# A state-space stage whose two layer norms take their sums in ScalarE passes with accumulation instead of VectorE's statistics

### Which function is being tuned?

```python
def _layernorm(x, axis=-1, eps=1e-05):
    m = jnp.mean(x, axis=axis, keepdims=True)
    v = jnp.var(x, axis=axis, keepdims=True)
    return (x - m) / jnp.sqrt(v + eps)

# _L0_attn_a_ref, the state-space block (d_inner 512, d_state 16, d_conv 4)
xz = x @ in_proj_w + in_proj_b
xc, z = jnp.split(xz, 2, axis=-1)
xc = silu(causal depthwise convolution of xc + conv_b)
dBu = xc @ x_proj_w + x_proj_b
delta_s, B, u = jnp.split(dBu, [d_state, 2 * d_state], axis=-1)
delta = jax.nn.softplus(delta_s @ dt_proj_w + dt_proj_b)
deltaA = jnp.exp(delta[..., None] * A)                      # A = -1 ... -16
deltaB_u = delta[..., None] * B[:, :, None, :] * u[..., None]
h = dA * h + dBu_                                           # over the 512 tokens
y = (h.sum(-1) + u * D) * jax.nn.silu(z)
return y @ out_proj_w + out_proj_b

# the whole
x = x + _L0_attn_a_ref(_layernorm(x), ...)      # state-space stage
x = x + _L0_ffn_ref(_layernorm(x), ...)         # its norm and routing are computed in the state-space stage too
x = x + _L0_attn_b_ref(_layernorm(x), ...)
x = x + _L0_ffn_ref(_layernorm(x), ...)
```

### What does the change do?

Both layer norms of the state-space stage get a new class of buffers, `SumNorm`. In place of VectorE's four `bn_stats` and four `bn_aggr`, the scaling by minus one and the addition of epsilon, ScalarE makes two passes over each of the four 128x256 tiles: `Copy` with scale -1/256 whose accumulated output is minus the mean, and `Square` with that as the bias, whose accumulated output is 256 times the variance. Each pass waits for the one before it and writes its elements into one of two bf16 spill buffers that nobody reads. GpSimd gets one instruction more for each norm, which scales the variance and adds epsilon. The places of many jobs in the turn, the order of the bank ring and the orders of the semaphore counts are changed on all engines; a turn has an unused place in the ring as before, and the other jobs are the same. The norms of the attention stage keep VectorE's statistics. The diff leaves out TensorE's part, in which 20-odd jobs move by one to four steps or change their order within one (the transposes of the routing's norm from steps 13 and 14 to 16 and 19, the output projection from 1, 7 and 8 to 1, 3, 5 and 7).

```diff
+class SumNorm:
+    def __init__(self, sb, sem, k, name):
+        self.k = k
+        self.spill = sb(name + "_spill", [P, 2, C], BF16)
+        self.away, self.var = sb(name + "_away", [P, NT]), sb(name + "_var", [P, NT])
+        self.veps, self.rstd, self.shift = (sb(name + n, [P, NT]) for n in ("_veps", "_rstd", "_shift"))
+        self.steps = Count(sem(name + "_steps"), 2 * NT)
+        self.powered = Count(sem(name + "_powered"), 2)
+        self.rstd_ready = Count(sem(name + "_rstd_ready"), 1)
+        self.ready = Count(sem(name + "_ready"), NT)
+def sum_means(act, n, x, row):
+    act.wait_ge(n.rstd_ready.sem, n.rstd_ready.at(row - 1, 1))
+    for j in range(NT):
+        act.wait_ge(n.steps.sem, n.steps.at(row, j - 1))
+        act.activation(n.spill[:, j % 2, :], x[:, j, :], ACT.Copy, scale=-1.0 / C,
+                       accum_out=n.away[:, j:j + 1]).then_inc(n.steps.sem, 1)
+def sum_squares(act, n, x, row):
+    for j in range(NT):
+        act.wait_ge(n.steps.sem, n.steps.at(row, NT + j - 1))
+        act.activation(n.spill[:, j % 2, :], x[:, j, :], ACT.Square, bias=n.away[:, j:j + 1], scale=1.0,
+                       accum_out=n.var[:, j:j + 1]).then_inc(n.steps.sem, 1)
+def sum_rstd(pool, n, row):
+    pool.wait_ge(n.steps.sem, n.steps.at(row, 2 * NT))
+    pool.wait_ge(n.ready.sem, n.ready.at(row - 1, NT))
+    pool.tensor_scalar(n.veps[:], n.var[:], 1.0 / C, EPS, ALU.mult, ALU.add).then_inc(n.powered.sem, 1)
+    pool.wait_ge(n.powered.sem, n.powered.at(row, 1))
+    pool.tensor_tensor(n.rstd[:], n.veps[:], n.k.minus_half[:], ALU.pow).then_inc(n.powered.sem, 1)
+    pool.wait_ge(n.powered.sem, n.powered.at(row, 2))
+    pool.tensor_tensor(n.shift[:], n.away[:], n.rstd[:], ALU.mult).then_inc(n.rstd_ready.sem, 1)
...
-        norm = PromptNorm(sb, sem, k, "norm")
+        norm = SumNorm(sb, sem, k, "norm")
...
 RING = 3
-RING_JOBS = ("G3", "Z0", "U2", "O0", "T0", "T1", "U3", "I0", "I1", "O1", "G0", "Z1", "I2", "I3", "S", "RT0", "RT1",
-             "DA0", "DA1", "DA2", "DA3", "G1", "RL", "U0", "Z2", "U1", "G2", "RP", "Z3", "-")
-MM_JOBS = ("G3", "Z0", "U2", "O0", "T0", "T1", "U3", "I0", "I1", "O1", "G0", "Z1", "I2", "I3", "RT0", "RT1", "S",
-           "DA0", "DA1", "DA2", "DA3", "G1", "RL", "U0", "Z2", "U1", "G2", "RP", "Z3")
-ACT_JOBS = ("U2", "T0", "T1", "U3", "RT0", "S", "RT1", "DA0", "DA1", "DA2", "DA3", "U0", "U1")
-DVE_JOBS = ("G3", "Z0", "O0", "I0", "I1", "O1", "G0", "Z1", "I2", "I3", "G1", "RL", "Z2", "G2", "RP", "Z3")
+RING_JOBS = ("Z0", "G3", "U2", "-", "O0", "T0", "U3", "T1", "I0", "I1", "O1", "G0", "I2", "I3", "Z1", "S",
+             "DA0", "RT0", "DA1", "DA2", "RT1", "DA3", "RL", "G1", "U0", "Z2", "U1", "G2", "RP", "Z3")
+MM_JOBS = ("Z0", "G3", "U2", "O0", "T0", "U3", "T1", "I0", "I1", "O1", "G0", "I2", "I3", "Z1", "S", "DA0",
+           "RT0", "DA1", "DA2", "RT1", "DA3", "RL", "G1", "U0", "Z2", "G2", "U1", "RP", "Z3")
+ACT_JOBS = ("U2", "T0", "T1", "U3", "S", "DA0", "DA1", "RT0", "DA2", "RT1", "DA3", "U0", "U1")
+DVE_JOBS = ("G3", "Z0", "O0", "I0", "O1", "I1", "G0", "Z1", "I2", "I3", "RL", "G1", "Z2", "RP", "G2", "Z3")
 TANH_JOBS = ("z3", "z0", "x0", "x1", "z1", "x2", "x3", "z2")
...
-        r = Router(sb, sem, k, 1, k.slots1, None, None, None, norm=PromptNorm)
+        r = Router(sb, sem, k, 1, k.slots1, None, None, None, norm=SumNorm)
...
-        def route_stats(dve, turn, row):
-            wait_taken(dve, turn, "O1")
-            prompt_stats(dve, r.norm, x1, row)
+        def route_means(act, turn, row):
+            wait_taken(act, turn, "O1")
+            sum_means(act, r.norm, x1, row)
+
+        def input_means(act, row):
+            act.wait_ge(x_ld.sem, x_ld.at(row, 16))
+            sum_means(act, norm, xt, row)
...
-                prompt_rstd(pool, norm, 0)
+                sum_rstd(pool, norm, 0)
                 shape_rest(pool, k)
                 def one_turn(turn, par):
                     for s in range(STEPS):
                         if has_main(turn):
                             input_step(pool, turn - 1, s)
-                        if s == 16 and has_late(turn):
-                            prompt_rstd(pool, r.norm, turn - 2)
-                        if s == 22 and has_first(turn + 1):
-                            prompt_rstd(pool, norm, turn + 1)
-                        if s == 26 and has_first(turn):
-                            softplus(pool, turn, par, 0)
-                        if s == 30 and has_first(turn):
-                            softplus(pool, turn, par, 1)
-                            softplus(pool, turn, par, 2)
-                        if s == 31 and has_first(turn):
-                            softplus(pool, turn, par, 3)
                         if 1 <= s < 1 + NT * K and has_late(turn - 1):
                             route_send(pool, r, turn - 3, s - 1)
                         if s == STEPS - 1 and is_turn(turn, 2):
                             pool.wait_ge(zeroed, 16 * ZN)
+                        if s == 18 and has_late(turn):
+                            sum_rstd(pool, r.norm, turn - 2)
+                        if s == 24 and has_first(turn + 1):
+                            sum_rstd(pool, norm, turn + 1)
+                        if s == 26 and has_first(turn):
+                            softplus(pool, turn, par, 0)
+                        if s == 29 and has_first(turn):
+                            softplus(pool, turn, par, 1)
+                        if s == 31 and has_first(turn):
+                            softplus(pool, turn, par, 2)
+                            softplus(pool, turn, par, 3)
...
+                input_means(act, 0)
+                sum_squares(act, norm, xt, 0)
                 prompt_apply(act, norm, xt, xt, 0)
                 def one_turn(turn, par):
...
                     for s in range(STEPS):
                         if main:
                             decay_step(act, row, 1 - par, s)
+                        if s == 0 and late:
+                            summed_copy(act, turn, turn - 2, 3)
                         if s == 1 and late:
                             gate_input(act, turn, 3)
-                            summed_copy(act, turn, turn - 2, 3)
                         if s == 2 and main:
                             gate_input(act, turn, 0)
                         if s == 5 and main:
...
                         if s == 6 and first:
                             for c in range(NC):
                                 turned(act, turn, par, c)
-                        if s == 7 and main:
+                        if s == 6 and main:
                             skip_input(act, turn, row, 3)
+                        if s == 7 and first:
+                            conv_input(act, turn, 0)
                         if s == 8 and first:
-                            conv_input(act, turn, 0)
+                            conv_input(act, turn, 1)
+                        if s == 8 and has_first(turn + 1):
+                            input_means(act, turn + 1)
                         if s == 9 and main:
                             summed_copy(act, turn, row, 0)
-                        if s == 9 and first:
-                            conv_input(act, turn, 1)
+                        if s == 11 and has_first(turn + 1):
+                            sum_squares(act, norm, xt, turn + 1)
+                        if s == 11 and first:
+                            tanh_x(act, turn, 0)
                         if s == 12 and first:
-                            tanh_x(act, turn, 0)
-                        if s == 13 and first:
                             tanh_x(act, turn, 1)
-                        if s == 13 and main:
+                        if s == 13 and late:
+                            route_means(act, turn, turn - 2)
+                        if s == 14 and first:
+                            conv_input(act, turn, 2)
+                        if s == 15 and main:
                             gate_input(act, turn, 1)
-                        if s == 13 and first:
-                            conv_input(act, turn, 2)
-                        if s == 14 and first:
+                        if s == 15 and first:
                             conv_input(act, turn, 3)
-                        if s == 15 and first:
                             tanh_x(act, turn, 2)
+                        if s == 16 and late:
+                            sum_squares(act, r.norm, x1, turn - 2)
                         if s == 17 and first:
                             tanh_x(act, turn, 3)
                         if s == 17 and late:
                             route_apply(act, turn, turn - 2)
-                            route_turned(act, turn, 0)
                         if s == 18 and is_turn(turn, 0):
                             act.wait_ge(loaded, 16 * CONSTS)
                             act.wait_ge(skip_ready, 1)
-                        if s == 19 and main:
+                        if s == 18 and main:
```

(131 more changed lines are left out.)

### Where does the old version spend its time?

The page is one execution under the profiler, slowest core; times in us unless marked ns, Lnnn a source line. Parts: engine busy times, 40 slices in busy tenths (PEclk is TensorE's granted clock), DMA queues, the critical chain, the costliest instruction groups (busy, mean ns, idle before and its releaser), DMA issues. The chain is left out here.

```text
span 2975.5 us, 48729 instructions
## 1 busy us (share of the span) xinstructions
PE 2764.6 (93%) x16944; PEld 2225.0 (75%) x16944; DVE 2275.4 (76%) x3610; ACT 1757.3 (59%) x3174; POOL 2188.8 (74%) x1437
## 2 busy tenths in 40 slices
PE   7899999999999899999996799999899997999998
PEld 3566656666666566666665799999898987999998
DVE  3998999999999998999988656565477775656564
ACT  4766776677667766776664445454366654544443
POOL 3889899899989899989987666666335547666664
PEclk8999999999999999999998899999999997999999
DMA  6131210221112111211125454545222234454542
GB/s 169 70 110 73 88 72 32 73 88 72 36 69 88 72 46 59 88 74 44 52 81 197 130 120 123 122 123 119 61 76 81 91 107 122 126 119 122 123 117 37
DMA packets 184191, 273.01 MB, mean 92 GB/s; under 512 B 35687, under 2 KB 156174, under 8 KB 175816
## 3 DMA queue, kind: packets, MB, share of 16 engines
q1 hardware_dynamic: 148680, 227.92, 23.1%
q0 software_dynamic: 35328, 42.76, 7.9%
HBM read 188.89 MB, written 94.72 MB: 95 GB/s over the span
## 5 line engine op out<-in xcount | busy, mean ns | idle before, releaser
L550 POOL TENSOR_TENSOR dbu<-du,bb 128x1024 f32<-128x1024 f32 x512 | 1196.1, 2361 | 26.3 <-DVE hs L703 22.9
L703 DVE TENSOR_TENSOR_SCAN hs<-da,dbu 128x1024 f32<-128x1024 f32 x512 | 1153.1, 2281 | 67.5 <-ACT da L638 31.9
L638 ACT ACTIVATE da<-delta 128x512 f32<-128x512 f32 x1024 | 567.9, 594 | 237.8 <-DVE hs L703 235.0
L808 PEld LDWEIGHTS yT<-ident,hs 128*128 128x128 f32 x4096 | 485.1, 147 | 144.1 <-issue 98.9
L808 PE MATMUL yT<-ident,hs 128*128 128x128 f32 x4096 | 542.2, 282 | 16.3 <-DVE hs L703 16.3
L1365 POOL TENSOR_TENSOR ffn_w_lo<-ffn_w,ffn_w_hi 128x512 fp32r<-128x512 f32 x240 | 320.5, 1339 | 80.4 <-ACT ffn_w_hi L1360 78.6
L1449 PE MATMUL ffn_hbank<-ffn_w_hi,ffn_hT_hi 128*128 128x256 f32 x1280 | 367.9, 287 | 0.3 <-DVE ffn_hT_lo L1436 0.3
L1451 PE MATMUL ffn_hbank<-ffn_w_hi,ffn_hT_lo 128*128 128x256 f32 x1280 | 360.8, 282 | 0.0
L1450 PE MATMUL ffn_hbank<-ffn_w_lo,ffn_hT_hi 128*128 128x256 f32 x1280 | 360.7, 282 | 0.0
L1414 PE MATMUL ffn_hbank<-ffn_rowsT_hi,ffn_w_hi 128*128 128x320 f32 x1024 | 318.8, 311 | 3.2 <-POOL ffn_w_lo L1365 3.2
L1415 PE MATMUL ffn_hbank<-ffn_rowsT_lo,ffn_w_hi 128*128 128x320 f32 x1024 | 318.2, 311 | 0.0
(11 more groups left out here) (260 smaller groups left out, 4961.0 us busy)
## 6 DMA issues: line engine op xcount, KB each, us to landing
bb<-b_rows SPq DMA_DIRECT2D x64, 1024.0 KB, 4.6
ffn_w<-L_ffn_W SPq DMA_DIRECT2D x60, 1024.0 KB, 6.1
slots<-empty SPq DMA_DIRECT2D x40, 530.0 KB, 8.2
empty<-slots SPq DMA_DIRECT2D x16, 662.5 KB, 4.8
ffn_rows<-slots SPq DMA_DIRECT2D x16, 662.5 KB, 4.8
xt<-L_attn_a_x SPq DMA_DIRECT2D x16, 512.0 KB, 3.9
x<-L_attn_a_x SPq DMA_DIRECT2D x16, 512.0 KB, 3.9
x_after_mamba<-x SPq DMA_DIRECT2D x16, 512.0 KB, 3.0
```

The source lines that it names most:

```text
L550: pool.tensor_tensor(dbu[:, s % DEEP], du[:, dt, :].unsqueeze(1).to_broadcast([P, SN, T]), bb[:, q * SN:(q + 1) * SN, :], ALU.mult).then_i ...
L638: ins = act.activation(da[:, s % 2, i, :], delta[:, par, dt, :], ACT.Exp, scale=-float(q * SN + i + 1))
L703: dve.tensor_tensor_scan(flat[0], flat[1], flat[2], 0.0, ALU.mult, ALU.add).then_inc(scanned.sem, 1)
L808: mm = pe.matmul(yT[:, j * P:(j + 1) * P], hs[:, s % DEEP, i, j * P:(j + 1) * P], k.ident[:], start=False, stop=(q == QS - 1 and i == SN - ...
```

### How fast was the old version?

| | |
|---|---|
| time, median of 3 runs | 2975.82 us (2975.64 to 2976.06) |
| the profiled execution: its own time, its span | 2977.32 us, 2975.5 us |
| TensorE matmul | busy 2764.6 us (93% of the span) |
| VectorE | busy 2275.4 us (76%) |
| GpSimd | busy 2188.8 us (74%) |
| ScalarE | busy 1757.3 us (59%) |
| mean granted clock | 0.971 |

### What was predicted before the run?

It bounded the gain by VectorE's statistics, 4.8 us a turn or 76 us over 16 turns, and by TensorE at 6.9 us a turn. 4.8 less some 2.5 of new waits gave 2.3 a turn, 37 us: 2939 us, range 2898 to 2984.

### Faster or slower?

The kernel now needs 3.3% more time.

The changed kernel takes 3074.93 us (3074.5 to 3075.62), against 2975.94 us for the kernel before in the same rounds: 99 us more, a ratio of 1.0333 (95% interval 1.0322 to 1.0344).

A forecast was written before the change was run, and what follows sets the result against it.

The forecast's parts named there:

- VectorE sets the pace by a little: State-space stage: VectorE, busy 90.2 us of a 98.3 us turn, sets the pace; removing its statistics gives at most 76 us.
- TensorE's 91.4 us, taken as the floor of a turn: State-space turn: TensorE's busy time leaves at most 6.9 us a turn to gain, even with no wait.
- ScalarE gets 11.5 us of passes a turn: ScalarE: 16 passes in four groups of 2.9 us, which makes it about 80 us of a turn, below the other engines.
- The passes make scans wait 2.5 us a turn: VectorE's scans: each group of passes makes one wait half to one us; some 2.5 us a turn taken off the saving.
- The longer chain to the routing's norm: GpSimd: the longer chain to this norm may hold it; no size given.
- The other side: Scans: four groups each stall 1.5 us, 6 us a turn against 4.8 saved, ending at 2995 us; chance of slower 0.16.
- The new places might close old waits: Job places in the turn: should they also close old waits, the gain comes near the bound, about 2900 us.

### Why was the prediction wrong?

The forecast was 2939 us, 37 us faster; measured are 3074.9, 99 us slower (before 2975.9).

**The main cause of the slowdown is one job's new place.** The layout made for the change puts the choice of experts behind scan 24 on VectorE instead of 23. There it runs beside GpSimd's 2.34 us products for the scan, and four instructions on tiles of 8 to 64 elements a partition, 0.76 us together before, take 5.76 us, the lengthened ones each ending with a product of GpSimd. In the changed kernel's last turn, where GpSimd is idle, the same four take 0.76 us. With this job alone put back one step the changed kernel took 3002.8 us: 72 of the 99 us were it and what waited for it, TensorE's 3.4 us a turn for the gate product behind it among that. The Trainium skill's page SBUF — State Buffer, section Who interferes with whom, states that a VectorE instruction with two inputs in SBUF contends with a GpSimd instruction that reads SBUF; the 2294 ns of the comparison, 226 before, agree.

**A second new place cost 15 us.** VectorE's product for the last gate of a turn, moved from step 28 to 30, freed its PSUM bank three steps after TensorE asked for it, and TensorE's wait of 5 us came back to VectorE over ScalarE. With this product, and ScalarE's input to the gate, at step 28 as well, the time went from 3002.8 to 2988.0 us.

**TensorE's clock followed.** The mean granted clock from 300 to 1300 us of the profile was 0.99 before, 0.94 in the changed kernel and 0.98 with both jobs moved. It fell behind TensorE's new waits and came back with them gone, so it belongs to their price; how much of the 99 us it is was not measured.

**Step by step:**

- *VectorE sets the pace by a little; its statistics hold it 4.8 us a turn, 76 us at most.* The first held as a reading of the kernel before. The statistics did go, but VectorE was busy 90.8 us a turn after and 90.2 before, since the choice took up 5.0 us. TensorE's 91.4 us, taken as the floor of a turn, became 95.1 at the lower clock.
- *ScalarE gets 11.5 us of passes a turn.* Mis-sized: 7.1 us. I added the pass and the accumulator's read, 0.52 + 0.20 us, but the read runs over the end of the pass: passes of means start 0.40 us apart, squares 0.49 us.
- *The passes make scans wait 2.5 us a turn, so that 2.3 us are gained, 37 us in all.* For the passes alone this was near: with the same places and the choice at step 23, passes instead of statistics gave 3002.8 instead of 3036.1 us, 33 us or 2.1 us a turn. They raised VectorE's waits for ScalarE from 8.0 to 10.7 us a turn, 2.7 against the 2.5 forecast. With each pass of the changed kernel cut to 8 of 256 features only 5 us of its 99 went, so there their length hardly matters.
- *The longer chain to the routing's norm may hold GpSimd.* It waited 3.2 us a turn for the squares, before 2.6 for VectorE's statistics: little.
- *The other side: stalls of 1.5 us for each group of passes, 2995 us.* Single waits of that size came (1.76 and 1.58 us ahead of scans), but VectorE waited 12.0 us a turn for ScalarE, before 1.3, and most of it not for the passes. With the new places and no passes it waited 87.3 us in the same 1000 us of the profile, with passes 115.4: three quarters are the places'.
- *The new places might close old waits, to 2900 us.* This is the step that failed. I gave the moves only an upside and no term in the sum. The upside came: VectorE's waits for TensorE, GpSimd and issue fell by some 5 us a turn. The costs were larger: with the statistics left on VectorE, the new places made the kernel 118 us slower (3093.8 us), and the passes took 19 us of that back, which leaves the 99.

**The hint was in the trace of before.** Two equal instructions on 4 elements, the addition of epsilon for either norm, differed threefold there:

```profile
L132 DVE TENSOR_SCALAR r_norm_veps<-r_norm_mv x11: 169/170/172, 300.4 to 1284.4; 128x4 f32<-128x4 f32 x11
L132 DVE TENSOR_SCALAR norm_veps<-norm_mv x10: 507/538/550, 396.1 to 1281.8; 128x4 f32<-128x4 f32 x10
```

(Durations in ns: least, median, most; then the starts of the first and the last.) One of the longer ones ended at 790.40 us, GpSimd's products at 790.37. And GpSimd's gap, in which the choice stood unharmed, was 2.89 us long, with 2.2 us from the logits' copy to the end of the choice: moved by one step of 3 us, with GpSimd where it was, the job had to leave it.

**What stays open.** Neither half of the change is good alone: passes put into the old places took 3091.4 us, with GpSimd waiting 8 us a turn for the squares and the choice again under GpSimd's products. So the costs of places and passes don't add, and "72 us for the choice" holds for this layout. With both jobs moved the kernel is still 12 us slower than before. Its scans run from 64.3 to 1629.3 us, 1565.0 us against 1561.8, so its turns are about as long as before: 4.8 us of statistics are saved in each, and VectorE waits 8.3 us for decays and tanh, before 1.3, while other waits are some 3 us shorter (5.0 to 1.9). Part of the rest is the collision once more: a copy of 4 elements behind the count of places takes 918 ns on average, in the kernel before 280. Which of the other moves make the waits was not tried. The other 10 us lie outside the scans: the first starts 5.3 us later, and 4.5 us come behind the last. The first norm's passes alone don't make the later start: with passes at the old places the first scan started at 59.2 us, 0.2 us later than before; with the new places and no passes, at 61.1 to 62.1; with both, at 63.7 to 64.3.

### What carries over to other kernels?

Before moving a small VectorE job, look at what GpSimd does at the new place: there a 0.2 us instruction whose operands all lie in SBUF can become one of GpSimd's length, while the scans, which read PSUM, were as short as before. Where equal instructions have different durations in a trace, find the neighbour that ends with the longer ones before anything is moved. And a change that comes with a new layout of all engines has two terms: give the layout one of its own, of either sign, and check for each moved job which bank or buffer it frees and who asks for it at what step.

### What did the runs show of the hardware?

A cast of 8 elements a partition, with one input, also took as long as GpSimd's instruction beside it (up to 2374 ns on average in the passes at the old places, 172 in the kernel before), and so did a comparison of 64 elements (2294 against 226). Scans of 1024 elements with decays in PSUM didn't: 2278 ns with GpSimd at work beside them. ScalarE's read of the accumulator, 0.20 us in its own row, added nearly nothing: four passes of 0.42 us and four reads took 1.60 us. A pass over 8 elements took 0.20 us (copy) and 0.29 us (square with a bias), one over 256 took 0.41 and 0.50 us.
